# The second layer's start: one load issued first, weight loads reordered, four weight splits moved by one turn

### Which function is being tuned?

```
mod = silu(c) @ wmod                                # 6 rows per sample: sa, ca, ga, sb, cb, gb
ga, gb = sign * max(abs, 0.25)
h = layernorm(x) * (1 + ca) + sa
qkv = h @ qkv_w.T + qkv_b                           # 256 -> 768
q, k = sigmoid(q), sigmoid(k)                       # 16 heads of 16
... flow attention: sums of q and k, normalisers, k.T @ v, q @ kv ...
x = x + ga * (out @ proj_w.T + proj_b)
h = layernorm(x) * (1 + cb) + sb
xr, xk = mu_r * h + (1 - mu_r) * h_prev, mu_k * h + (1 - mu_k) * h_prev
x = x + gb * sigmoid(xr @ W_r.T) * (relu(xk @ W_k.T)**2 @ W_v.T)
```

### What was edited?

ScalarE issues the load of sample 0 before it waits for anything. SyncE issues the two qkv chunks first, then the five vectors, then the rest. The waits for the vectors, masks and pads, and the `gp` product, move into the first split, so `mod_rows` no longer has them ahead of it, but the first qkv cast now comes after the `gp` product in VectorE's order, which is after the layernorm statistics of sample 0. The other four chunks are split ahead of turn 2, and TensorE waits for them only before the projection of turn 2.

```diff
-                for n in {0: range(qkv_chunks), 1: range(qkv_chunks, len(chunks))}.get(i, ()):
+                for n in {0: range(qkv_chunks), 2: range(qkv_chunks, len(chunks))}.get(i, ()):
                     split(n)
...
         @block.sync
-            for dst, src in ((qkb, ...), (pb, ...), (mur, ...), (muk, ...)):
-                sp_.dma_start(dst[:, :], src).then_inc(s["vec"], 16)
-            sp_.dma_start(vb[:, :], bc(w["v_bias"], [P, D])).then_inc(s["vec"], 16)
             for n, (name, a, b) in enumerate(chunks):
+                if n == 2:
+                    vectors()        # the five loads above, pb first
...
         @block.scalar
             def split_hi(n):
+                if n == 0:
+                    act.wait_ge(s["pad"], 4)
+                    act.wait_ge(s["gp"], 1)
+                    act.wait_ge(s["vec"], 16 * 5)
...
-            act.wait_ge(s["pad"], 4)
-            act.wait_ge(s["gp"], 1)
-            act.wait_ge(s["vec"], 16 * 5)
...
-                if -1 in live:
+                if -1 in live and 0 in live:
                     load_x(ja)
...
+            load_x(0)
             turns(act, turn, split_hi)
...
         @block.vector
             def split_lo(n):
+                if n == 0:
+                    dve.wait_ge(s["vec"], 16 * 5)
+                    dve.wait_ge(s["mask"], 6)
+                    dve.wait_ge(s["pad"], 4)
+                    dve.tensor_tensor(mod[..GA rows times proj_bias..]).then_inc(s["gp"], 1)
...
-            dve.wait_ge(s["vec"], 16 * 5)
-            dve.wait_ge(s["mask"], 6)
-            dve.wait_ge(s["pad"], 4)
             mod_rows(dve, s["chain"], [0], mod, mag, sign, range(6))
-            dve.tensor_tensor(mod[..GA rows times proj_bias..]).then_inc(s["gp"], 1)
...
         @block.tensor
                 if 2 in live:
                     pe.wait_ge(s["ol"], i2 * KT + KT)
+                    if 3 not in live:
+                        pe.wait_ge(s["w_lo"], len(chunks))
...
-            turns(pe, turn, lambda n: pe.wait_ge(s["w_lo"], n + 1))
+            turns(pe, turn, lambda n: pe.wait_ge(s["w_lo"], n + 1) if n < 2 else None)
```

More of the change, by code:

```diff
@@ L1225, in _, with vectors @@
         def _(sp_):
-            for dst, src in ((qkb, w["qk_bias"]), (pb, w["proj_bias"]), (mur, w["mu_r"]), (muk, w["mu_k"])):
-                sp_.dma_start(dst[:, :], src).then_inc(s["vec"], 16)
-            sp_.dma_start(vb[:, :], bc(w["v_bias"], [P, D])).then_inc(s["vec"], 16)
+            def vectors():
+                for dst, src in ((pb, w["proj_bias"]), (qkb, w["qk_bias"]), (mur, w["mu_r"]), (muk, w["mu_k"])):
+                    sp_.dma_start(dst[:, :], src).then_inc(s["vec"], 16)
+                sp_.dma_start(vb[:, :], bc(w["v_bias"], [P, D])).then_inc(s["vec"], 16)
             for n, (name, a, b) in enumerate(chunks):
+                if n == 2:
+                    vectors()
                 if n >= len(stage):
@@ L1434, in split_lo @@
             def split_lo(n):
+                if n == 0:
+                    dve.wait_ge(s["vec"], 16 * 5)
+                    dve.wait_ge(s["mask"], 6)
+                    dve.wait_ge(s["pad"], 4)
+                    dve.tensor_tensor(mod[:, :, 6 * KT:7 * KT], mod[:, :, GA * KT:(GA + 1) * KT],
+                                      bc(pb[:, :].unsqueeze(1), [P, NS, KT]), ALU.mult).then_inc(s["gp"], 1)
                 name, a, b = chunks[n]
@@ L1438, in split_lo @@
                                   ALU.subtract).then_inc(s["w_lo"], 1)
-            dve.wait_ge(s["vec"], 16 * 5)
-            dve.wait_ge(s["mask"], 6)
-            dve.wait_ge(s["pad"], 4)
             mod_rows(dve, s["chain"], [0], mod, mag, sign, range(6))
-            dve.tensor_tensor(mod[:, :, 6 * KT:7 * KT], mod[:, :, GA * KT:(GA + 1) * KT],
-                              bc(pb[:, :].unsqueeze(1), [P, NS, KT]), ALU.mult).then_inc(s["gp"], 1)
             def mixed(dst, mu, done):
```

### What does the profiler show before the change?

One profiled execution on the slowest core, in us unless ns is written; L12 is line 12 of the kernel. 1 busy time (PEld: TensorE's weight loads), 2 busy tenths in 40 slices (PEclk: granted clock), 3 DMA queues, 4 the chain that ended last, 5 costly groups with the idle time before them and its releaser, 6 DMA issues. The chain is left out here.

```text
span 2241.2 us, 30438 instructions
## 1 busy us (share of the span) xinstructions
PE 2107.6 (94%) x11280; PEld 1714.7 (77%) x11280; DVE 1433.2 (64%) x2620; ACT 1062.9 (47%) x1687; POOL 652.9 (29%) x460
## 2 busy tenths in 40 slices
PE   5899999999999999999999999995599999999985
PEld 5778887788877888778878788784478888888864
DVE  5456666666666666666665666652357878787864
ACT  4344444444444444444444444431456666666642
POOL 1123333233332333323333333332122323222221
PEclk8799999999999999999999999998699999999987
DMA  5000000000000000000000000001010101011100
GB/s 171 11 1 20 10 10 10 10 20 10 10 19 1 20 10 10 20 2 18 11 10 19 10 10 10 10 10 49 24 38 29 56 31 56 28 56 34 42 35 22
DMA packets 17983, 54.68 MB, mean 24 GB/s; under 512 B 3392, under 2 KB 3904, under 8 KB 17856
## 3 DMA queue, kind: packets, MB, share of 16 engines
q10 hardware_dynamic: 11520, 41.95, 5.3%
q1 hardware_dynamic: 6336, 11.06, 1.5%
HBM read 36.23 MB, written 16.78 MB: 24 GB/s over the span
## 5 line engine op out<-in xcount | busy, mean ns | idle before, releaser
L533 POOL TENSOR_TENSOR a_silu<-a_silu,a_route_w_spread 128x512 f32<-128x512 f32 x128 | 181.1, 1414 | 612.6 <-ACT a_silu L432 612.6
L432 ACT ACTIVATE a_silu<-a_bank 128x512 f32<-128x512 f32 x256 | 152.7, 596 | 319.0 <-PE a_bank L995 303.9
L537 POOL TENSOR_TENSOR a_act_sum<-a_silu 128x512 f32<-128x512 f32 x128 | 177.6, 1387 | 237.3 <-DVE a_silu L800 237.3
L443 ACT CAST a_act_sum_hi<-a_act_sum 128x512 fp32r<-128x512 f32 x128 | 79.0, 617 | 295.9 <-POOL a_act_sum L537 295.2
L792 DVE TENSOR_TENSOR a_silu<-a_bank,a_silu 128x512 f32<-128x512 f32 x128 | 88.3, 689 | 115.7 <-PE a_bank L52 115.6
L806 DVE TENSOR_TENSOR a_act_sum_lo<-a_act_sum,a_act_sum_hi 128x512 fp32r<-128x512 f32 x128 | 87.7, 685 | 103.6 <-ACT a_act_sum_hi L443 103.5
L796 DVE TENSOR_TENSOR a_act_lo<-a_silu,a_act_hi 128x512 fp32r<-128x512 f32 x128 | 122.4, 956 | 46.1 <-ACT a_act_hi L436 46.1
L800 DVE TENSOR_TENSOR a_silu<-a_bank,a_silu 128x512 f32<-128x512 f32 x128 | 87.5, 684 | 75.5 <-PE a_bank L995 74.3
L50 PE MATMUL a_bank<-a_h_hi,a_Wg_hi 128*128 128x512 f32 x256 | 112.8, 441 | 4.3 <-DVE mod L857 4.3
L993 PE MATMUL a_bank<-a_u_hi,a_B_hi 128*128 128x512 f32 x256 | 108.4, 423 | 0.0
L50 PE MATMUL a_bank<-a_h_hi,a_Wu_hi 128*128 128x512 f32 x256 | 102.7, 401 | 0.2 <-DVE a_silu L800 0.2
(11 more groups left out here) (341 smaller groups left out, 5958.9 us busy)
## 6 DMA issues: line engine op xcount, KB each, us to landing
a_x<-in_x ACTq DMA_DIRECT2D x16, 512.0 KB, 3.5
mid<-a_x ACTq DMA_DIRECT2D x16, 512.0 KB, 2.6
b_x<-mid ACTq DMA_DIRECT2D x16, 512.0 KB, 3.3
b_x_back<-mid ACTq DMA_DIRECT2D x16, 512.0 KB, 3.2
out<-b_x_back ACTq DMA_DIRECT2D x16, 512.0 KB, 2.6
a_route_w_spread<-in_wmod SPq DMA_DIRECT2D x4, 256.0 KB, 3.5
a_silu<-in_Wg SPq DMA_DIRECT2D x2, 512.0 KB, 4.5
a_silu<-in_wmod SPq DMA_DIRECT2D x4, 256.0 KB, 3.2
```

Source lines behind the costliest of these rows:

```text
L432: act.activation(sg[:, j, :], gate_ps[:, :], ACT.Silu).then_inc(s["silu"], 1)
L533: pool.tensor_tensor(sg[:, 1, :], sg[:, 1, :], rwbs[:, p, 1, :], ALU.mult).then_inc(s["sw"], 1)
L537: pool.tensor_tensor(cb[:, :], sg[:, 0, :], sg[:, 1, :], ALU.add).then_inc(s["comb"], 1)
```

### How fast was the old version?

| what | us |
|---|---|
| median of 3 runs (range) | 2239.95 (2239.25 to 2243.94) |
| the profiled execution, its own time | 2242.89 |
| its span | 2241.2 |
| TensorE busy, share of the span | 2107.6 (94%) |
| VectorE busy | 1433.2 (64%) |
| ScalarE busy | 1062.9 (47%) |
| TensorE busy in 1560:1570, 1570:1580, 1580:1590, 1600:1610, 1610:1620 | 0.00, 4.75, 2.80, 4.60, 5.48 of 10 each |
| TensorE busy in 1736:1768 (all lags live), of 32 | 31.83 |
| granted TensorE clock in 1570:1590 / 1600:1610 / 1650:1660 | 0.50 / 0.67 / 1.00 of full |
| first 512 KB qkv load: issued 1559.12, time to landing | 5.3 |
| median time to landing of the four loads of x (512 KB) in 1555:1660 | 3.7 |
| ScalarE casts of the two qkv chunks | 1.03 and 0.61 |
| VectorE rests of the two qkv chunks | 1.22 and 0.68 |
| ScalarE casts of the other four chunks, 1598.90 to 1601.05 | 0.60 to 0.61 each |

### What was predicted before the run?

TensorE was taken not to bind, idle most of 1556 to 1620 us; a chain of short steps from sample 0's load did. Turns 0 to 2 sum to 5.8 + 6.0 - 2.5 = 9.3 us, 2239.95 to 2230.7 us, range 2227.5 to 2234.5.

### What happened to the run time?

The edit hardly moved the run time (-0.39%).

The changed kernel takes 2232.7 us (median of 8 runs, 2231.32 to 2233.7) against 2241.29 us for the kernel before, run beside it (8 runs, 2238.29 to 2243.94). The ratio is 0.9961 with a 95% interval of 0.9950 to 0.9972, which is 8.7 us off with 6.3 to 11.2 us as bounds.

A forecast was written before the change was run, and what follows sets the result against it.

The forecast's parts named there:

- one chain of short steps: Layer's start: the end follows short steps from the load of sample 0, so cuts there reach the end in full.
- Turn 0: Square 7.2 us earlier from the early load, less about 1.4 us for the first qkv cast's wait; spread moves 5.8 us.
- the order of the weights: Turn 0: x shares the DMA engines with the qkv chunks, whose first took 5.3 us; square put at about 1562.3.
- Turn 1: Without the wait for four rests the spread starts 5.2 us earlier; with a high clock, together 6.0 us.
- a clock that stays up: Turn 1: with the idle time gone, the eight spreads take 1.0 instead of 1.9 us.
- Turn 2: Four VectorE rests ahead of the product and norm of sample 2 give back 2.4 us, the clock 0.1; 2.5 in all.
- a clock that falls more: Turn 2: a TensorE clock falling more gives back 0.1 us.
- the casts run beside the rests: Turn 2: ScalarE's four casts run beside VectorE's four rests, with no time of their own in the sum.
- The strongest way to no gain: Late x leaves 3 us in turn 0, turn 2 loses 10: 2241 us; within 0.2% 0.10, slower 0.03.

### Why the prediction came out right, and which steps of it did not

Measured were 8.7 us of gain (ratio 0.9961, interval 0.9950 to 0.9972; 2232.7 us) where 9.3 us were predicted (2230.7 us). The main cause is the early issue of the load of the first sample: with that half alone (load first, qkv weights ahead of the vectors, the small product behind the statistics, the later splits left at turn 1) the kernel took 2235.1 us beside 2242.67 us, 7.0 us off, and 7.6 us off in a second measurement. Of the three edits in that half the load is the one that gains: the statistics' first step starts 7.76 us earlier, while the other two cost time (below). Moving the splits alone took 3.4 us off.

Times below are taken from the layer's first DMA issue. Three points are compared: ScalarE's modulation (its scale and shift of the normalised sample) in turns 0, 1 and 2.

- That the layer's start is one chain of short steps, and that what is cut there reaches the end: right. With the early load alone, TensorE's wait for the last split in turn 1 stayed at 5.40 us, just shifted, and the modulation of the third sample (turn 2) came 7.0 us earlier.
- Turn 0, predicted 7.2 us for the load less 1.4 us for the cast behind the small product: measured 7.76 less 1.39 (the square, ScalarE's first step on the sample, at 4.90 us instead of 12.66; the spread, TensorE's first product of the norm, at 15.58 instead of 21.95). The load took 4.9 us to land, where the estimate had taken the 5.3 us of a qkv chunk in a crowd.
- Of the order of the weights, the prediction said only that x shares the DMA engines with them. That share is a cost of the change: with the vectors issued first again, x landed in 3.5 us and the first spread came 1.3 us earlier. The first cast waited for the small product on VectorE and not for its weights, in either order. The Trainium skill, page "DMA: Bandwidth & Descriptors", section "Issuing engines are not separate DMA queues", says that DMAs started by different engines run on the same 16 DMA engines and interleave. This case agrees: the ScalarE load took 4.9 us beside the SyncE loads and 3.5 us ahead of them.
- Turn 1, predicted 5.2 us for TensorE's wait for the last split and 0.8 for a clock that stays up, 6.0 in all: measured 5.35 us from the modulation of turn 0 to that of turn 1. The wait went from 5.40 to 0.26 us. The clock did not stay up: the eight spreads took 1.48 us, and the transposes behind them 1.91 us, as long as at half clock. With the splits moved alone the clock did stay up (1.06 and 1.04 us), and the stretch gained 6.6 us. So the step was right but for the part of the clock, and that part differed from execution to execution: the eight spreads took 1.48 and 1.54 us in two profiles of the changed kernel and 1.06 us in two kernels that differ from it only behind this place.
- Turn 2, predicted 2.4 us back for VectorE's four rests, 0.1 for a clock that falls more, and nothing for ScalarE's four casts, "beside them". The stretch from the modulation of turn 1 to that of turn 2 grew by 3.60 us (3.05 in a second profile). The rests took 2.41 us, as predicted. The term that was mis-sized is the clock: 1.14 us (0.65 in the second profile) were lost ahead of the rests, where TensorE worked longer at the lower level. The first two q sigmoids of the second sample were 2.28 us apart against 1.64, and four transposes took 1.09 us against 0.63. Where the clock rose sooner (sigmoids 1.56 us apart, with the vectors issued first) the stretch grew by 2.36 us, the rests alone. Why it rose later in some executions stays open.
- That the casts run beside the rests was right for the sum and left something out. They stand ahead of the token copies (q and k, turned by TensorE and copied back), 0.52 us apart. TensorE waits for those copies with its second transposes and then the flow sums, and ScalarE's copy of these sums stands ahead of the modulation: a second path, as long as VectorE's within 0.3 us. With the rests alone moved behind the norm the stretch was still 30.60 us and the layer 674.11 us. With rests and casts both moved behind the modulation it was 26.44 us, as short as without any split there, and the kernel took 2230.85 us beside 2233.39 us for the full change. To take one of two equal paths away gave nothing. The casts can't go behind the modulation without the rests, which wait for them, so what the casts alone cost was not measured.
- Behind turn 2 the prediction had nothing, and the profiles differ by 2.3 us there (601.70 us before and 599.43 us after from the modulation of turn 2 to the end). The same remainder was 598.25 and 601.64 us in two profiles of one and the same kernel (the early load alone), so this part of the profiled span's gain belongs to no step. With 1.18 us of a later start of the layer on the other side, it brings the sum of the steps (6.36 + 5.35 - 3.60 = 8.1 us) to the 9.2 us between the two spans. That the forecast total came so near is then partly chance: turn 0 gave 0.6 us more than forecast, turns 1 and 2 together 1.75 instead of 3.5, and the timed 8.7 us lies between their sum of 8.1 and the forecast 9.3, with an interval wide enough for both.
- The strongest way to no gain (x only at 1565, both engines' splits in series, half clock): x landed 4.9 us after its issue and not late. In turn 2 the splits of both engines did lengthen two paths, but side by side and not in series, and half clock held for part of the turn, so 3.6 us came back and not ten.

### What carries over to other kernels?

When a pipeline's fill is a chain, put the first item's load ahead of every wait and, if nothing else of that size is needed soon, ahead of the other loads too: here the weights that travelled beside it delayed it by 1.3 us and were themselves not waited for. When work is moved to another turn, look at every engine that does a part of it: each part lies in front of what its own engine hands on. Here the splits lengthened turn 2 by 2.4 us at its head and by nothing up to the modulation once both parts stood behind it. When a part is taken off one path and the time does not move, look for a second path that ends at the same instant before calling the part free.

### What did the runs show of the hardware that was not expected?

- TensorE's granted clock fell at different moments in two executions of one kernel. Stretches of 10 us of the changed kernel's first profile and, last, one of its second (busy us of TensorE, weight loads, VectorE, ScalarE and GpSimd, then the granted clock, DMA share and GB/s):

```profile
1610.00:1620.00 10.00, 10.00 (x86) 7.67 (x85) 1.48 (x3) 3.22 (x10) 0.00 (x0) 0.93 0.01 2
1620.00:1630.00 10.00, 8.31 (x44) 7.46 (x44) 5.59 (x18) 7.73 (x13) 1.02 (x1) 0.58 0.00 0
...
1620.00:1630.00 10.00, 6.60 (x42) 4.30 (x42) 7.36 (x20) 7.17 (x14) 1.02 (x1) 0.86 0.00 0
```

  In the first it was at 0.58, near the lower level of 1.2 GHz, right behind 10 us of unbroken work. In the second it was at 0.86 over the same stretch. Two profiles of the early load alone differ by 3.6 us in the length of the layer while their marks up to turn 2 agree within 0.2 us; in the slower one the q and k products of turn 2 start slower (first two sigmoids 1.63 us apart against 1.37). A gain of less than that can't be read from one profile's span in this kernel.
- VectorE and GpSimd slowed each other. The VectorE subtraction b_h_lo, with both inputs in SBUF, takes 1.23 us by itself; in the kernel before, in turn 2, it began at 1642.53 while GpSimd's sum b_ln_xs ran (1642.20, 1.27 us), and took 2.02 us. In the changed kernel the sum fell on the small product b_out_factor instead, which took 1.22 us and not 0.23. The rows of the kernel before come first, then those of the changed kernel:

```profile
1642.20 1.27 POOL L89 TENSOR_TENSOR b_ln_xs<-b_x 128x512 f32<-128x512 f32 x1 [9.11 <-DMA b_x<-mid]
...
1642.53 2.02 DVE L1520 TENSOR_TENSOR b_h_lo<-b_h,b_h_hi 128x1024 fp32r<-128x1024 f32 x1 [1.79 <-ACT b_h_hi L1306]
...
1634.58 1.27 POOL L89 TENSOR_TENSOR b_ln_xs<-b_x 128x512 f32<-128x512 f32 x1 [11.35 <-DMA b_x<-mid]
1634.72 1.22 DVE L1518 SCALAR_TENSOR_TENSOR b_out_factor<-b_gated_inverse,b_competition_inverse 128x64 f32<-128x64 f32 x1
...
1635.86 1.21 DVE L1526 TENSOR_TENSOR b_h_lo<-b_h,b_h_hi 128x1024 fp32r<-128x1024 f32 x1
```

  The Trainium skill, page "SBUF — State Buffer", section "Who interferes with whom", says that a VectorE instruction with two SBUF inputs contends with a GpSimd instruction that reads SBUF, and that the port pair they share is an exclusive lock. These rows agree: the product began 0.14 us behind the GpSimd sum and ended at 1635.94, 0.09 us behind it. The other way round GpSimd lost: with the vectors issued first, the same sum began 0.16 us behind a VectorE subtraction (1662.25 and 1662.09) and took 2.21 us.
